# An attention and ternary feed-forward layer on one core: the next head's query cast by ScalarE between the second and third exponential, and its low part taken by VectorE before the first turn

## The diff under test

ScalarE's cast of the next q moves from behind the fourth exponential to a place between the second and the third. VectorE's subtraction for the low part moves from behind the fourth reciprocal to a place ahead of the third reciprocal and of the first turn. No instruction is added or left out.

```diff
             # ScalarE, in the loop over the four tiles i of a head
                         nc.scalar.activation(t, t, ACT.Exp, bias=negmax[:, n % 2, i:i + 1], scale=SCALE,
                                              accum_out=rowsum[:, n % 2, i:i + 1]).then_inc(exp_done, 1)
-                    if n < N - 1:
-                        next_q(g, n)
-                    else:
-                        if g < G - 1:
-                            next_q(g, n)
+                        if i == 1:
+                            if n < N - 1 or g < G - 1:
+                                next_q(g, n)
             # VectorE, in the same head
                     reciprocal(head, par, 1)
                     divide(head, par, 0)
                     divide(head, par, 1)
+                    if n < N - 1 or g < G - 1:
+                        next_q(g, n)
                     reciprocal(head, par, 2)
                     if head:
                         dve.wait_ge(turn_sent[1 - par], 16 * ((head - 1) // 2 + 1))
                     turn(head, par, 0)
                     divide(head, par, 2)
                     turn(head, par, 1)
                     reciprocal(head, par, 3)
-                    if n < N - 1 or g < G - 1:
-                        next_q(g, n)
                     turn(head, par, 2)
                     divide(head, par, 3)
                     turn(head, par, 3).then_inc(turn_done, 1)
```

## The computation

```python
# B=4 sequences, 512 positions, 512 wide; 16 heads of 128 in 4 groups; a group of 4 heads shares k and v
q = einsum('bsh,he->bse', x, w_q);  k, v = split(einsum('bsh,he->bse', x, w_kv), 2, -1)
scores = einsum('bqgpd,bkgd->bgqpk', q, k) * 128**-0.5
probs = softmax(where(causal, scores, -inf), -1)
ctx = einsum('bgqpk,bkgd->bqgpd', probs, v)
x = layernorm(x + ctx.reshape(b, sq, 2048) @ w_dense)
wu, wg, wd = ternary(W_up), ternary(W_gate), ternary(W_down)   # mean(|w|) times -1, 0 or 1
x = layernorm(x + (silu(x @ wu.T) * (x @ wg.T)) @ wd.T)
```

## Baseline

| what | value |
|---|---|
| median of 3 runs | 1084.51 us (1083.9 to 1085.41) |
| the profiled execution's own time | 1086.06 us |
| its span | 1084.3 us |
| TensorE matmul busy | 1048.5 us (97%) |
| VectorE busy | 767.1 us (71%) |
| ScalarE busy | 465.1 us (43%) |
| GpSimd busy | 367.5 us (34%) |
| mean granted TensorE clock | 0.989 |

### One profiled run, no edit

One profiled execution on the slowest core, in us unless ns is written; L12 is line 12 of the kernel. 1 busy time (PEld: TensorE's weight loads), 2 busy tenths in 40 slices (PEclk: granted clock), 3 DMA queues, 4 the chain that ended last, 5 costly groups with the idle time before them and its releaser, 6 DMA issues.

```text
span 1084.3 us, 15004 instructions
## 1 busy us (share of the span) xinstructions
PE 1048.5 (97%) x5014; PEld 885.5 (82%) x5014; DVE 767.1 (71%) x2125; ACT 465.1 (43%) x1098; POOL 367.5 (34%) x256
## 2 busy tenths in 40 slices
PE   8799999999999999999999998799999999999997
PEld 7588888788888888888887887678888888888885
DVE  5576767788888888888888988775665355445656
ACT  6365455556555555565555453332222222222220
POOL 4246323333444334334434333551152033123101
PEclk9899999999999999999999999899999999999999
DMA  7677675756665665665473443511021011011022
GB/s 258 222 241 261 183 253 179 239 180 200 192 199 175 174 199 185 202 190 165 158 224 117 148 141 122 150 50 39 1 69 49 1 43 48 27 31 48 11 78 78
DMA packets 94846, 149.90 MB, mean 138 GB/s; under 512 B 8240, under 2 KB 59440, under 8 KB 94768
## 3 DMA queue, kind: packets, MB, share of 16 engines
q1 hardware_dynamic: 87856, 136.34, 40.2%
q10 hardware_dynamic: 6912, 12.59, 3.8%
HBM read 94.37 MB, written 54.53 MB: 137 GB/s over the span
## 4 chain that ended last, share of the span: by engine, by line
PE 85%; DVE 4%; ACT 3%; POOL 2%; DMA 2%; issue 2%; SPq 1%; POOLq 0%; ACTq 0%; DVEq 0%
PE ps L1205 64%; PE ps L1423 10%; PE ps L1241 10%; POOL wd_lo L551 1%; ACT probs L763 1%; SPq L397 1%; PE ps L1338 1%; DMA aside<-turned 1%; DMA raw<-in_w_q 1%; DVE resid_late L906 0%; DVE probs L1024 0%; DVE turned L1000 0%; DMA v_aside<-stage 0%; PE ps L1308 0%; DVE mid_lo L842 0%
## 5 line engine op out<-in xcount | busy, mean ns | idle before, releaser
L573 POOL TENSOR_TENSOR pt_lo<-pt_lo,pt_hi 128x512 fp32r<-128x512 f32 (+1 forms) x128 | 200.2, 1585 | 281.5 <-ACT pt_hi L714 280.6
L763 ACT ACTIVATE probs<-probs,negmax 128x128 f32<-128x128 f32 (+3 forms) x256 | 140.9, 552 | 204.6 <-DVE negmax L1029 204.6
L594 POOL TENSOR_SCALAR raw<-fraw,nthr 128x512 f32<-128x512 f32 x48 | 85.1, 1777 | 199.3 <-DVE wk_hi L923 78.4
L1205 PE MATMUL ps<-xt_hi,wa_lo 128*128 128x512 f32 x384 | 150.8, 393 | 0.0
L1205 PE MATMUL ps<-xt_lo,wa_hi 128*128 128x512 f32 x384 | 150.8, 393 | 0.0
L1205 PE MATMUL ps<-xt_hi,wa_hi 128*128 128x512 f32 x384 | 150.5, 392 | 0.0
L1000 DVE STREAM_TRANSPOSE turned<-probs 128x256 f32<-128x256 f32 (+1 forms) x384 | 137.5, 384 | 5.3 <-DMA aside<-turned 3.1
L1241 PE MATMUL ps<-pt_hi,vals 128*128 128x512 f32 (+3 forms) x512 | 123.8, 315 | 0.0
L1205 PE MATMUL ps<-wd_hi,mid_hi 128*128 128x512 f32 x256 | 102.3, 400 | 8.5 <-DVE resid_late L870 6.2
L1024 DVE CUSTOM_DVE_ANT_0 probs<-ps,mask 128x256 f32<-128x256 f32 (+2 forms) x192 | 102.3, 551 | 1.8 <-PE ps L1205 0.9
L746 ACT ACTIVATE probs<-ps,scales 128x512 f32<-128x512 f32 x64 | 44.2, 690 | 135.0 <-PE ps L1205 135.0
(11 more groups left out here) (136 smaller groups left out, 2164.6 us busy)
## 6 DMA issues: line engine op xcount, KB each, us to landing
aside<-turned SPq DMA_DIRECT2D x64, 640.0 KB, 3.0
pt_lo<-aside SPq DMA_DIRECT2D x256, 160.0 KB, 3.1
v_aside<-stage SPq DMA_DIRECT2D x16, 512.0 KB, 4.7
vals<-v_aside SPq DMA_DIRECT2D x16, 512.0 KB, 5.7
resid<-in_x_t SPq DMA_DIRECT2D x16, 256.0 KB, 4.9
raw<-in_w_q SPq DMA_DIRECT2D x16, 256.0 KB, 4.4
fraw<-in_w_up ACTq DMA_DIRECT2D x16, 256.0 KB, 3.1
raw<-in_w_dense SPq DMA_DIRECT2D x16, 256.0 KB, 5.2
```

Source lines behind the costliest of these rows:

```text
L573: nc.gpsimd.tensor_tensor(to, to.bitcast(F32), in_quarters(pt_hi[:, :], lo, hi).bitcast(F32), ALU.subtract).then_inc(pt_split, 1)
L594: nc.gpsimd.tensor_scalar(below[m % len(below)], fraw[:, m % FRAW, :], nthr[:, which:which + 1], None, ALU.is_lt).then_inc(below_done, 1)
L763: nc.scalar.activation(t, t, ACT.Exp, bias=negmax[:, n % 2, i:i + 1], scale=SCALE, accum_out=rowsum[:, n % 2, i:i + 1]).then_inc(exp_done, 1)
L1205: last = mm(bank_ap, w, v, start=n == 0, stop=n == len(terms) - 1)
```

## Measured

New time over old: 0.9965, so close to no change.

Over 20 runs each, the kernel with the change takes 1080.69 us (median), the kernel before 1084.88 us. The ratio is 0.9965 with a 95% interval of 0.9956 to 0.9974: 3.8 us faster (1084.88 x 0.0035), with an interval of 2.8 to 4.8 us. The profiled execution took 1082.58 us, its span is 1080.8 us.

A forecast was written before the change was run, and what follows sets the result against it. TensorE was taken to bound the kernel where the change acts, its matmuls busy for 97% of the span. From 1084.5 us, 1.2 us gained and 0.7 us lost gave 1084.0 us, range 1082.2 to 1086.4 us.

The forecast's parts named there:

- A usual head: Low part of q ends at 405.94 us, scores reading it start at 409.64: 3.7 us of slack, an earlier one buys nothing.
- the second head: Longest wait for the low part, 6.6 us; casting ahead of the third and fourth exponential saves about 1.2 us.
- ScalarE was to stand for the projection: In a usual head ScalarE stands about 0.7 us; last exponentials and turns come 0.5 to 1.2 us later, nearly all in slack.
- the sum: Whole kernel: 1084.5 - 1.2 + 0.7 = 1084.0 us.
- One or two handovers of the dense weights: Group changes where TensorE waited for the dense weights' low parts: one or two may lose 0.7 us each, some 0.7 in all.
- The wait for the low part near 589 us: Counted as nothing: behind it the out-projection waits for weights split by ScalarE, then GpSimd; 2.4 us together with that near 672.
- The wait near 672 us: Counted as nothing: the chain goes on through the turns, VectorE's work there is unchanged; 2.4 us together with that near 589.
- The slower side that was named: ScalarE's stop not absorbed where VectorE is nearly full, 0.7 us for some five to eight heads: about 1088 us.

## Review

### Why the prediction was wrong

The prediction was 1084.0 us, with a range from 1082.2 us, and no change as the likeliest; measured was 1080.69 us, 3.8 us (2.8 to 4.8) less than before.

The main cause: the two moves fit into each other. VectorE makes the low part of q while ScalarE does the third exponential, and it is ready 2.26 us behind the row maxima in place of 3.52 us where q is projected in time, while VectorE's run to the store of its turned block shortens from 5.27 to 4.98 us. Of these 0.29 us, 0.16 us stand in one place in head 61: before, the low part started 0.20 us behind the start of the fourth reciprocal and 0.04 us behind the end of the cast; after, the turn that follows that reciprocal starts 0.04 us behind its start. Neither half alone gives the gain: with the cast alone the kernel took 1092.2 us (6.6 us slower), since VectorE stood for the delayed third exponential (96.3 us of such waits in place of 57.0 us); with the low part alone it took 1100.8 us (15.3 us slower), since VectorE stood 1.16 us in a head for the cast.

Where the gain reaches the end was read from the traces of six kernels, the one before, the one after and four with the new order in some heads only, each divided at the first scores of some heads (counted from 0): about 1.4 us up to head 3, 1.0 us behind head 61, 0.5 us where the dense weights of the second and third group are handed over, 0.2 us at those of the last, 3.1 us in all. These are means over two or three single executions, and the first two are uncertain; the whole is measured, its division is an estimate. The remaining 0.7 us are not assigned.

Step by step:

- A usual head was said to have 3.7 us of slack, so that an earlier low part buys nothing there. Right: from head 3 to head 14 the traces with the old and the new order take 128.54 to 128.55 us alike, though in that stretch too ScalarE waited in heads for the projection.
- In the second head the chain was to lose the third and fourth exponential, 1.2 us. Right as to the chain, which holds 0.99 us of exponentials there in place of 2.29 us. The size is less sure: the stretch up to head 3 took 58.2 us on average in three traces with the new order and 59.6 us in three with the old, but the single values spread by 0.5 us with the old and by 1.15 us with the new, and the kernels before and after differ by 0.7 us.
- ScalarE was to stand for the projection, about 0.7 us in a usual head, and the turns to come later by 0.5 to 1.2 us, nearly all of it in slack. Right in size where it happens (0.66 us in a typical head, 13.2 us over the span), but it happens in 23 heads of 63. Where q was ready the turns did not come later: the store behind them was issued 0.29 us earlier. In many of the heads where ScalarE stood it came 0.48 us later. That VectorE's run gets shorter had no term in the sum.
- One or two handovers of the dense weights were to lose 0.7 us in all. This step failed, and in its sign. In heads 21, 37 and 53, where ScalarE casts these weights, the low part of q was ready 2.26 or 2.27 us behind the maxima, so ScalarE did not stand: the exponentials begin late there, and the projection was done. The handover gained instead: against the starts of the heads ahead of them, heads 23 and 39 begin 0.31 and 0.26 us earlier. At the first handover GpSimd's first low part of these weights took 1.59 us before, starting 0.02 us behind VectorE's last division; after, that division starts 0.30 us ahead of it, and the low part took 1.30 us (first the kernel before, then the kernel after):

```profile
268.26 0.45 DVE L989 TENSOR_SCALAR probs<-probs,rinv 128x512 f32<-128x512 f32 x1
268.28 1.59 POOL L551 TENSOR_TENSOR wd_lo<-raw,wd_hi 128x512 fp32r<-128x512 f32 x1 [4.03 <-ACT wd_hi L675]
```

```profile
268.93 0.44 DVE L987 TENSOR_SCALAR probs<-probs,rinv 128x512 f32<-128x512 f32 x1
269.23 1.30 POOL L551 TENSOR_TENSOR wd_lo<-raw,wd_hi 128x512 fp32r<-128x512 f32 x1 [4.04 <-ACT wd_hi L675]
```

- The wait for the low part near 589 us was to count for nothing, as the weights come next. Nearly right: head 54 starts 1.18 us earlier, and 1.01 us of it go back into the wait for the weights, which grew from 0.9 to 2.1 us.
- The wait near 672 us was to count for nothing, since the chain goes on through the turns and VectorE has the same work there. This is the step that failed most: the stretch behind head 61 is 1.0 us shorter by the means. In the profile before, VectorE's last division of that head took 1.46 us (0.45 us in the kernel after) while GpSimd worked, and that put the turns on the chain. In two kernels with the old order in head 61 and no such collision, the chain goes through the four exponentials, the cast, the low part and TensorE's scores, after a wait of 1.4 us. With the new order this wait is gone, head 62 starts 1.26 us earlier, and the chain goes through the turns again, but these end sooner: the store is issued 0.29 us earlier than in those two kernels, and 1.3 us earlier than in the profile before. So both paths got shorter, and the prediction had followed only one. The chain at this place in the kernel after (start us, us, what):

```profile
668.03 0.50 DVE qt_lo L840
...
670.55 0.78 DVE turned L998 x2
...
671.35 2.93 DMA aside<-turned
```

- How much of the 1.0 us this gives stays open: with the new order in heads 1, 53 and 61 alone the wait was gone as well, and the stretch behind head 61 was only 0.3 us shorter in its one trace.
- The sum was thus short on the side of the gains: up to 1.0 us behind head 61 and 0.7 us at the handovers were left out, and 0.7 us were charged for a loss that did not come.
- The slower side that was named, a stop of ScalarE that VectorE can't absorb, did not happen with both halves. It is what happens with the cast alone.

What stays open: the stretches from head 14 to 17 and from 58 to 61. In the first, VectorE's first turns wait for the store of the head before, 6.4 to 9.7 us on its way in the traces of the old order and of the cast alone; in some executions the old order leaves TensorE 0.8 us without the low part at head 15. The new low part stands ahead of that wait, and no wait for it was seen at head 15 in the two traces that have it there. The clock adds to it: falls of it cost 1.6 us each, and they struck the profile before at head 60 and the profile after at head 16, so that they cancel in the two spans. The mean granted clock was 0.991 over the 20 executions of the kernel after, and 0.989 and 0.990 over 29 and 17 of the kernel before, recorded at other times; whether the change makes falls rarer was not isolated. They are not the main cause: at a mean granted clock of 0.989 the kernel after took 1082.9 us (4 executions) and the kernel before 1086.8 us (8), at 0.991 1081.5 us (3) and 1083.7 us (5), at 0.992 1079.8 us (10) and 1084.2 us (6).

### What to carry to other kernels

When a producer is moved ahead on one engine, look at what its consumer on the next engine does in the time that the move delays: the cast moved ahead of an exponential pays only if the engine waiting for that exponential is given the cast's own follow-up to do meanwhile. Judge a wait that "is not on the chain" by more than one execution's chain: here one collision of 1.0 us hid that the wait is next in line. And before a delay is charged to a handover, see whether the engine would stand there at all: a usual head doesn't tell.

### What the hardware showed

- VectorE and GpSimd slow each other. In the kernel before, from 672 us:

```profile
672.60 3.29 POOL L573 TENSOR_TENSOR pt_lo<-pt_lo,pt_hi 128x512 fp32r<-128x512 f32 x2 [4.67 <-ACT pt_hi L714]
672.72 1.46 DVE L989 TENSOR_SCALAR probs<-probs,rinv 128x512 f32<-128x512 f32 x1
```

The division began 0.12 us behind GpSimd's subtraction and took 1.46 us; in the kernel after it had ended before GpSimd began, and took 0.45 us. The other way round, GpSimd's instruction that began 0.02 us behind a division took 1.59 us in place of 1.30 us. The Trainium skill, page "SBUF — State Buffer", section "Who interferes with whom", says that a `tensor_scalar` of VectorE in a two-port mode and GpSimd want the same pair of ports, and that whichever issues first holds it for the whole instruction. The traces agree in that the later of the two was the longer one both times. That the hold lasts the whole instruction they do not show: GpSimd's lost 0.29 us, where 0.43 us of the division were left.

- TensorE's clock fell behind some waits and not behind others of the same length. Granted clock (the column PEclk, the third number from the end) from 211 to 214 us and from 654 to 657 us, in the kernel before and then in the kernel after:

```profile
211.00:214.00 3.00, 2.93 (x16) 2.66 (x17) 3.00 (x11) 1.00 (x2) 2.66 (x2) 1.00 0.77 277
654.00:657.00 3.00, 3.00 (x9) 2.27 (x9) 2.79 (x11) 0.00 (x0) 0.00 (x0) 0.53 0.54 151
```

```profile
211.00:214.00 3.00, 3.00 (x11) 2.71 (x11) 1.95 (x8) 1.35 (x2) 2.06 (x2) 0.50 0.96 334
654.00:657.00 3.00, 3.00 (x15) 2.47 (x14) 2.52 (x11) 0.20 (x1) 0.00 (x0) 1.00 0.77 204
```

Ahead of the first window TensorE had waited 1.73 us (before, clock stays at 1.00, 2.4 GHz) and 1.81 us (after, clock at 0.50, 1.2 GHz); ahead of the second 1.77 us (before, falls) and 1.07 us (after, stays). With the new order in heads 58 to 60 a wait of 2.11 us ahead of head 16 was followed by no fall. A fall made the head 1.58 us longer (10.77 against 9.19 us from head 16 to 17) and 1.60 us at the other place (11.18 against 9.58 us).

- Behind the long wait of the second head the clock is back at 1.00 at about 50 us in both traces, though TensorE began 1.35 us earlier in the kernel after. So the head was still slow for longer, and half of that lead, 0.64 us, was lost by head 3.
